# Order of the last expert's output tiles in a mixture-of-experts kernel

### What is the reference?

```python
capacity = int(CAP_RATIO * N / E)          # 307 of N = 2048 tokens, E = 8
logits = xf @ Wg
scores, idx = jax.lax.top_k(logits, TOP_K) # TOP_K = 2
weights = jax.nn.softmax(scores, axis=-1)
...
for k in range(TOP_K):
    ...
    xg = xpad[buf]
    h = jnp.einsum('ecd,edh->ech', xg, W1)           # D = 192, 2H = 1024
    act = h[..., :H] * jax.nn.silu(h[..., H:])
    ye = jnp.einsum('ech,ehd->ecd', act, W2)
    ...
    out = out.at[buf.reshape(-1)].add((w_buf[..., None] * ye).reshape(E * capacity, D), mode='drop')
```

### What was edited?

Only the last expert changes. Its output tiles 0 and 1 are computed between block 5 and block 6 (`EARLY = 6`), on all three engines. After block 7, tiles 2 and 3 are each accumulated over hidden blocks 0 to 2 first, and then each over hidden block 3; tile 4 follows whole. The five tiles use banks 4, 5, 6, 7, 0 in place of 4, 5, 2, 3, 4, and tile 4 no longer waits for tile 0's `y`. The other experts keep their order and banks.

```diff
@@ -293,6 +293,7 @@
         HI_AT = {0: 0, 2: 1, 3: 2, 5: 3, 6: 4}
         LO_AT = {1: 0, 3: 1, 4: 2, 6: 3}
         BLOCKS = [(c, j) for c in range(2) for j in range(NH)]
+        EARLY = 6
 
 
         REST_B = 2 * P
@@ -304,6 +305,7 @@
             return FRONT_TILES, SLOT_TILES, FRONT_TILES * P, USED, bank[6], REST_B
 
         Y_BANK = [4, 5, 2, 3, 4]
+        Y_BANK_LAST = [4, 5, 6, 7, 0]
 
         def load_w1(queue, e, b):
             w1e = w1[bass.ds(e, 1), :, :].rearrange("e k n -> (e k) n")
@@ -634,8 +636,22 @@
                     s.wait_ge(act_ready, HT * e + n + 1)
                     nc.scalar.copy(ah[:, j, lo:hi], act[n % 3][:, 0:hi - lo]).then_inc(a_hi, 1)
 
+                def half_y(t):
+
+                    s.wait_ge(y_done, SLOT_TILES * e + t + 1)
+                    if t >= 2 or not first:
+                        s.wait_ge(y_ready, SLOT_TILES * e + t - 1)
+                    m = min(P, USED - t * P)
+                    home = (Y_BANK_LAST if last else Y_BANK)[t]
+                    nc.scalar.activation(y_part[t % 2][0:m, :], bank[home][0:m, C:2 * C], ACT.Copy,
+                                         scale=wt[b][0:m, t:t + 1]).then_inc(y_half, 1)
+
                 for n, (c, j) in enumerate(BLOCKS):
                     lo, hi = CHUNKS[c]
+                    if last and n == EARLY:
+                        s.wait_ge(wt_ready, e + 1)
+                        half_y(0)
+                        half_y(1)
                     s.wait_ge(h_done, HT * e + n + 1)
                     if n >= 2 or not first:
                         s.wait_ge(act_ready, HT * e + n - 1)
@@ -653,27 +669,19 @@
                             s.wait_ge(y_done, SLOT_TILES * e)
                         split_hi(half if b == 0 else half + 1, 1 - b, HI_AT[n])
                 hidden_hi(HT - 1)
-
-                def half_y(t):
-
-                    s.wait_ge(y_done, SLOT_TILES * e + t + 1)
-                    if t >= 2 or not first:
-                        s.wait_ge(y_ready, SLOT_TILES * e + t - 1)
-                    m = min(P, USED - t * P)
-                    nc.scalar.activation(y_part[t % 2][0:m, :], bank[Y_BANK[t]][0:m, C:2 * C], ACT.Copy,
-                                         scale=wt[b][0:m, t:t + 1]).then_inc(y_half, 1)
+                if last:
+                    for t in range(2, SLOT_TILES):
+                        half_y(t)
+                    return
 
                 s.wait_ge(wt_ready, e + 1)
-                if not last:
-                    slots_hi(e + 1, 0)
+                slots_hi(e + 1, 0)
                 half_y(0)
                 half_y(1)
-                if not last:
-                    slots_hi(e + 1, 1)
+                slots_hi(e + 1, 1)
                 for t in range(2, SLOT_TILES):
                     half_y(t)
-                if not last:
-                    split_hi(half if b == 0 else half + 1, 1 - b, PIECES - 1)
+                split_hi(half if b == 0 else half + 1, 1 - b, PIECES - 1)
 
             experts(s, expert)
 
@@ -902,8 +910,22 @@
                     V.tensor_tensor(al[:, j, lo:hi], act[n % 3][:, 0:hi - lo], ah[:, j, lo:hi].bitcast(F32),
                                     ALU.subtract).then_inc(a_lo, 1)
 
+                def take_y(t):
+                    v.wait_ge(y_done, SLOT_TILES * e + t + 1)
+                    m = min(P, USED - t * P)
+                    home = (Y_BANK_LAST if last else Y_BANK)[t]
+                    v.wait_ge(y_half, SLOT_TILES * e + t + 1)
+                    V.scalar_tensor_tensor(out=y[0:m, t, :], in0=bank[home][0:m, 0:C],
+                                           scalar=wt[b][0:m, t:t + 1], in1=y_part[t % 2][0:m, :],
+                                           op0=ALU.mult, op1=ALU.add).then_inc(y_ready, 1)
+
                 for n, (c, j) in enumerate(BLOCKS):
                     lo, hi = CHUNKS[c]
+                    if last and n == EARLY:
+                        v.wait_ge(wt_ready, e + 1)
+                        v.wait_ge(added, 16 * SLOT_TILES * e)
+                        take_y(0)
+                        take_y(1)
                     if n >= 3 or not first:
                         v.wait_ge(a_lo, HT * e + n - 2)
                     v.wait_ge(sil_ready, HT * e + n + 1)
@@ -926,20 +948,12 @@
 
                 v.wait_ge(wt_ready, e + 1)
 
-                def take_y(t):
-                    v.wait_ge(y_done, SLOT_TILES * e + t + 1)
-                    m = min(P, USED - t * P)
-                    v.wait_ge(y_half, SLOT_TILES * e + t + 1)
-                    V.scalar_tensor_tensor(out=y[0:m, t, :], in0=bank[Y_BANK[t]][0:m, 0:C],
-                                           scalar=wt[b][0:m, t:t + 1], in1=y_part[t % 2][0:m, :],
-                                           op0=ALU.mult, op1=ALU.add).then_inc(y_ready, 1)
-
+                if last:
+                    for t in range(2, SLOT_TILES):
+                        take_y(t)
+                    return
                 if not first:
                     v.wait_ge(added, 16 * SLOT_TILES * e)
-                if last:
-                    for t in range(SLOT_TILES):
-                        take_y(t)
-                    return
                 slots_lo(e + 1, 0)
                 take_y(0)
                 take_y(1)
@@ -1133,11 +1147,33 @@
             turn_rows(0, 0, 0, 0)
 
             def expert(e, half, b, first, last):
+                def out_tile(t, at=range(NH)):
+                    m = min(P, USED - t * P)
+                    if t == 0:
+                        pe.wait_ge(w_lo, PIECES * (e + 1))
+                    pe.wait_ge(a_lo, HT * e + (NH if (t + 1) * P <= CHUNK else NH + at[-1] + 1))
+                    if t == 0 and not first:
+                        pe.wait_ge(y_ready, SLOT_TILES * e)
+                    if t == SLOT_TILES - 1 and not last:
+                        pe.wait_ge(y_ready, SLOT_TILES * e + 1)
+                    acc = bank[(Y_BANK_LAST if last else Y_BANK)[t]][0:m, 0:2 * C]
+                    cols = slice(t * P, t * P + m)
+                    for j in at:
+                        T.matmul(acc, ah[:, j, cols], w_2[b][:, j, :, :].rearrange("p h n -> p (h n)"),
+                                 start=(j == 0), stop=(j == NH - 1))
+                        mm = T.matmul(acc[:, 0:C], al[:, j, cols], w_2[b][:, j, 0, :],
+                                      start=False, stop=(j == NH - 1), skip_group_check=True)
+                    if at[-1] == NH - 1:
+                        mm.then_inc(y_done, 1)
+
                 pe.wait_ge(w_lo, PIECES * e + W1_PIECES)
                 for n, (c, j) in enumerate(BLOCKS):
                     lo, hi = CHUNKS[c]
                     if first and n == 2:
                         turn_rows(0, 0, 0, 1)
+                    if last and n == EARLY:
+                        out_tile(0)
+                        out_tile(1)
                     if n >= 2 or not first:
                         pe.wait_ge(act_ready, HT * e + n - 1)
                     if n == 1 and not first:
@@ -1158,31 +1194,18 @@
                         mm = T.matmul(o, lo_b[b][:, cols], x_b[:, lo:hi], start=False, stop=True)
                     mm.then_inc(h_done, 1)
 
-                def out_tile(t):
-                    m = min(P, USED - t * P)
-                    if t == 0:
-                        pe.wait_ge(w_lo, PIECES * (e + 1))
-                    pe.wait_ge(a_lo, HT * e + (NH if (t + 1) * P <= CHUNK else HT))
-                    if t == 0 and not first:
-                        pe.wait_ge(y_ready, SLOT_TILES * e)
-                    if t == SLOT_TILES - 1:
-                        pe.wait_ge(y_ready, SLOT_TILES * e + 1)
-                    acc = bank[Y_BANK[t]][0:m, 0:2 * C]
-                    cols = slice(t * P, t * P + m)
-                    for j in range(NH):
-                        T.matmul(acc, ah[:, j, cols], w_2[b][:, j, :, :].rearrange("p h n -> p (h n)"),
-                                 start=(j == 0), stop=(j == NH - 1))
-                        mm = T.matmul(acc[:, 0:C], al[:, j, cols], w_2[b][:, j, 0, :],
-                                      start=False, stop=(j == NH - 1), skip_group_check=True)
-                    mm.then_inc(y_done, 1)
-
-                if not last:
-                    nxt = half if b == 0 else half + 1
-                    turn_rows(e + 1, nxt, 1 - b, 0)
+                if last:
+                    out_tile(2, range(NH - 1))
+                    out_tile(3, range(NH - 1))
+                    out_tile(2, [NH - 1])
+                    out_tile(3, [NH - 1])
+                    out_tile(4)
+                    return
+                nxt = half if b == 0 else half + 1
+                turn_rows(e + 1, nxt, 1 - b, 0)
                 out_tile(0)
                 out_tile(1)
-                if not last:
-                    turn_rows(e + 1, nxt, 1 - b, 1)
+                turn_rows(e + 1, nxt, 1 - b, 1)
                 for t in range(2, SLOT_TILES):
```

### Where does the old version spend its time?

One profiled execution on the slowest core, in us unless ns is written; L12 is line 12 of the kernel. 1 busy time (PEld: TensorE's weight loads), 2 busy tenths in 40 slices (PEclk: granted clock), 3 DMA queues, 4 the chain that ended last, 5 costly groups with the idle time before them and its releaser, 6 DMA issues.

```text
span 227.8 us, 4487 instructions
## 1 busy us (share of the span) xinstructions
PE 205.6 (90%) x1351; PEld 188.7 (83%) x1351; DVE 160.3 (70%) x509; ACT 128.4 (56%) x320; POOL 118.6 (52%) x130
## 2 busy tenths in 40 slices
PE   7998799879847999999999999999999999999930
PEld 2785599764416999999999999999999999999920
DVE  2663999988713599588598678679678868956520
ACT  2353764463301676587578578577568658745510
POOL 5102122100077264885887787687687683185184
PEclk9999999965995999999999999999999999999995
DMA  6638366779623292593395486287278253034043
GB/s 210 179 112 233 83 171 197 180 189 295 184 69 100 72 286 76 82 277 96 42 262 129 57 219 169 50 195 191 55 144 233 69 52 31 0 36 49 0 47 41
DMA packets 28015, 29.40 MB, mean 129 GB/s; under 512 B 6915, under 2 KB 24544, under 8 KB 28000
## 3 DMA queue, kind: packets, MB, share of 16 engines
q1 hardware_dynamic: 18656, 17.28, 25.7%
q0 software_dynamic: 7680, 9.05, 23.6%
q10 hardware_dynamic: 1664, 2.88, 4.7%
HBM read 19.86 MB, written 9.35 MB: 128 GB/s over the span
## 4 chain that ended last, share of the span: by engine, by line
PE 74%; DVE 9%; DMA 6%; POOL 4%; ACT 3%; issue 2%; SPq 1%; POOLq 0%; DVEq 0%; ACTq 0%
PE low L1173 6%; PE bank L1173 5%; PE first L1157 4%; PE first L1154 4%; PE first L1150 4%; PE first L1158 4%; PE first L1151 4%; PE low L1157 4%; PE low L1158 4%; PE low L1151 4%; PE low L1154 4%; PE low L1150 4%; PE first L967 3%; PE both L1173 3%; PE low L1175 2%; PE bank L1175 2%
## 5 line engine op out<-in xcount | busy, mean ns | idle before, releaser
L500 POOL DMA_INDIRECT out<-y,goal x40 | 65.9, 1648 | 36.6 <-DVE y L933 27.4
L480 POOL DMA_INDIRECT rows<-rows_dram,source x40 | 42.3, 1058 | 35.9 <-DMA rows_dram<-row 18.9
L902 DVE TENSOR_TENSOR al<-act,ah 128x308 fp32r<-128x308 f32 x64 | 30.1, 471 | 1.0
L635 ACT CAST ah<-act 128x308 fp32r<-128x308 f32 x64 | 28.4, 443 | 1.8 <-DVE act L910 1.8
L910 DVE TENSOR_TENSOR act<-low,sil 128x308 f32<-128x308 f32 x32 | 15.3, 479 | 12.0 <-ACT sil L642 11.9
L642 ACT ACTIVATE sil<-first 128x308 f32<-128x308 f32 x32 | 13.7, 428 | 16.4 <-PE first L1158 15.3
L642 ACT ACTIVATE sil<-low 128x308 f32<-128x308 f32 x32 | 13.7, 429 | 13.3 <-PE low L1158 12.4
L910 DVE TENSOR_TENSOR act<-first,sil 128x308 f32<-128x308 f32 x32 | 15.3, 479 | 7.6 <-ACT sil L642 6.8
L1150 PE MATMUL first<-xh_a,hi_a 128*128 128x308 f32 x64 | 20.1, 314 | 0.7 <-ACT xh_a L625 0.7
L1157 PE MATMUL first<-x_b,hi_b 128*128 128x308 f32 x64 | 20.1, 313 | 0.0
L1154 PE MATMUL first<-xl_a,hi_a 128*128 128x308 f32 x64 | 19.9, 311 | 0.1
(11 more groups left out here) (172 smaller groups left out, 563.0 us busy)
## 6 DMA issues: line engine op xcount, KB each, us to landing
raw_b<-w SPq DMA_DIRECT2D x12, 256.0 KB, 3.8
raw_a<-w SPq DMA_DIRECT2D x6, 512.0 KB, 5.3
raw<-w SPq DMA_DIRECT2D x6, 384.0 KB, 6.2
gram_dram<-gram SPq DMA_DIRECT2D x8, 230.0 KB, 2.9
xt<-x_tokens SPq DMA_DIRECT2D x4, 384.0 KB, 4.5
out<-xt SPq DMA_DIRECT2D x4, 384.0 KB, 4.7
rows_dram<-row SPq DMA_DIRECT2D x3, 386.0 KB, 3.5
raw_b<-w ACTq DMA_DIRECT2D x4, 256.0 KB, 3.9
```

The lines of the kernel that those rows point to most:

```text
L480: G.indirect_dma_start(out=rows[b][:, t, :], out_offset=None, in_=rows_dram, in_offset=bass.IndirectOffsetOnAxis(ap=source[:, n:n + 1], ax ...
L500: nc.gpsimd.indirect_dma_start(out=out, out_offset=bass.IndirectOffsetOnAxis(ap=goal[0:m, n:n + 1], axis=0), in_=y[0:m, t, :], in_offset=N ...
L635: nc.scalar.copy(ah[:, j, lo:hi], act[n % 3][:, 0:hi - lo]).then_inc(a_hi, 1)
L902: V.tensor_tensor(al[:, j, lo:hi], act[n % 3][:, 0:hi - lo], ah[:, j, lo:hi].bitcast(F32), ALU.subtract).then_inc(a_lo, 1)
```

### How fast was the old version?

| | |
|---|---|
| time, median of 3 | 227.65 us (227.59 to 231.21) |
| profiled execution | 229.64 us, span 227.8 us |
| PE busy | 205.6 us (90%) |
| DVE busy | 160.3 us (70%) |
| ACT busy | 128.4 us (56%) |
| POOL busy | 118.6 us (52%) |
| in 201.00 to 212.50 us (last expert's blocks) | PE 11.50 us busy, granted clock 1.00 |
| in 212.50 to 218.20 us (its output tiles) | PE 5.68 us busy, granted clock 1.00 |
| in 218.20 to 227.80 us | PE 0.00 us, POOL 5.71 us busy |

### Faster or slower?

The edit cost 0.81% of the run time.

The changed kernel took 231.15 us, median of 23 runs (228.81 to 234.03), beside 230.61 us for the kernel before (227.41 to 232.4, 23 runs as well). The ratio is 1.0081, with a 95% interval of 1.0043 to 1.0119: slower, within 2%. The runs of one kernel lie up to 5 us apart, so the traces are compared from a fixed point inside them: the start of the first matmul of the last expert's block 0 (200.91 us before, 200.51 us after). A distance is a time counted from this point. The medians and ranges are of all executions, while a ratio with its interval compares only the fast ones, those within 1.5% of the fastest of their own kernel, so it is not 231.15 / 230.61 = 1.0023.

What follows compares the result with a forecast made beforehand. The prediction took GpSimd's chain of five scatter-adds to bound the end: tile 2's result at 219.7 us, GpSimd at 220.5 us, two more stores at 1.87 us each, fifth at 224.25 us. It predicted 228.7 us, range 227.9 to 229.2 us.

Steps and rivals of the forecast that it cites:

- The first store: End of span, GpSimd: tile 0's scatter-add could start near 212.7 us instead of 215.72 us, 3 us earlier.
- the sum: Last expert: tile 2 starts at 209.51 + 0.2 + 2.28 + 2.82 + 1.65 = 216.5 us; fifth store 1.05 us later.
- The wait behind block 7: TensorE before tile 2's first piece: nothing to do until block 6's low part is ready, about 1.65 us.
- the fifth store: Last scatter-add on GpSimd: starts at 224.25 us instead of 223.21 us, 1.05 us later.
- The wait for block 3's low part: TensorE ahead of the early tiles, which need that part for tile 0: 0.2 us.
- The two tiles: Early tiles 0 and 1 on TensorE, from about 209.7 us: 2.28 us.
- tile 2's result: Behind block 7: 2.35 us after tile 2's start, plus 0.86 us for three pairs of tile 3; at 219.7 us.
- the level that the sum was added to: Whole kernel: time of the kernel before, taken as 227.65 us, the median of three runs.

### Why the time was missed, and why the mechanism held

**The main cause of the outcome.** The last expert's stretch grew by 1.20 us (26.89 to 28.09 us from its first matmul to the end of the span) because TensorE, with tiles 0 and 1 done early, had nothing to run behind block 7 and waited 1.48 us for block 6's low part. Tile 2 so started 2.02 us later (15.72 us instead of 13.70 us from that matmul; most of the rest is a wait of 0.27 us ahead of the early tiles), and its result took 0.92 us longer, as three pairs of tile 3's matmuls now stood inside it. Before, its store, the third of five that GpSimd issues in order, had stood 1.71 us in the queue (219.47 - 216.96 - 0.80 us); 2.02 + 0.92 - 1.71 = 1.23 us is what was left, and it started at 19.79 us instead of 18.56 us. The fourth and fifth followed at the usual pace, so the span ended as much later. With only the two tiles put back behind the blocks, new banks kept and tiles 2 and 3 still accumulated in two pieces, the end came at 26.84 us; with one of the two put back, at 27.02 and 26.91 us in two measurements.

**The first store came forward nearly as forecast, and that was worth nothing.** The prediction had it start near 212.7 us in the trace of the kernel before, 3 us earlier, which is 11.8 us behind the last expert's first matmul. It started 12.12 us behind it, against 14.81 us before, so 2.7 us earlier: the early tiles began 0.07 us later than the sum had them, and the way from their first matmul to the store took 3.25 us instead of 3.0 us. The stores are a queue with a pace of 1.87 us, and the fifth sets the end; an early first store helps only if the later results keep up. The third result was late, and GpSimd idled 4.08 us before it.

**The wait behind block 7 was as forecast.** The prediction let tile 2 wait for block 6's low part, 1.65 us from the time at which TensorE could have issued it. From block 7's last matmul at 214.45 us (the next would have followed near 214.6 us) to tile 2 at 216.23 us it was about 1.6 us; the profile counts 1.48 us, from the end of the matmul. Its root is the order of operations. Block 6's cast stands behind block 7's SiLU on ScalarE, and its low part behind block 7's product on VectorE. Moving the early tiles one block later, with that order kept, left the wait at 1.49 us; moving the cast and low part of block 6 ahead as well removed it, and the end came at 26.57 us from the first matmul instead of 27.81 us. That is 0.32 us ahead of the kernel before in the traces, which the ratio of 0.9993 (0.9949 to 1.0037) can't confirm. With the early tiles where the change has them, the new order was not tried. The Trainium skill, "Trainium Architecture — The Big Picture", section "Inside one NeuronCore", says that each engine has its own instruction stream and that they meet only at semaphores; the traces of these last two kernels agree: with the tiles in the same place, and only the cast and the low part of block 6 moved within their streams, TensorE's wait behind block 7 went from 1.49 us to nothing, so the low part of block 6 was late by its place in two streams and not by its data. A wait of 0.40 us for block 7's own low part was left.

**The sum in the last expert was a little small.** The prediction had the fifth store, and with it the end, 1.05 us later; the store came 1.23 us and the end 1.20 us later. Two terms ahead of tile 2 account for most of it. The wait for block 3's low part ahead of the early tiles was put at 0.2 us: block 6 started 8.60 us after the first matmul before the change, the early tiles 8.87 us after it now, so it was 0.27 us. The two tiles were put at 2.28 us and took 211.74 - 209.38 = 2.36 us. Together 0.15 us. From its first matmul tile 2's result took 219.50 - 216.23 = 3.27 us instead of the 3.21 us of the sum (2.35 and 0.86).

**The step that failed is the level that the sum was added to.** The prediction took 227.65 us, the median of three runs, as the time of the kernel before and wrote 228.7 us with a range of 227.9 to 229.2 us. Over 23 runs the kernel before had a median of 230.61 us and a spread from 227.41 to 232.4 us, so the level was 2.96 us too low, while the change in the last expert was 0.15 us off; the three runs had two of the fastest four. The measured 231.15 us lies above the whole range for that reason. The hint was at hand: the third run was 231.21 us, and the profiled execution, from which every term was read, 229.64 us. From that execution the measured step leads to the changed kernel's profiled one: 229.64 + 1.20, less 0.40 us as the last expert was reached sooner, is 230.44 us, and 230.38 us was measured. A range of 1.3 us around a sum of differences can't hold a level that moves by 3 us. As a ratio, 228.7 / 227.65 = 1.0046, the forecast is inside the measured interval (1.0043 to 1.0119), near its lower end; the measured 1.0081 itself lies above the range's upper end, 229.2 / 227.65 = 1.0068.

**What stays open.** 1.20 us are 0.5% of 230.61 us. The medians of 23 runs each differ by less, 0.54 us or 0.2%, and the measured ratio, 1.0081, says more. Its interval includes 0.5%, so nothing else has to be found in the change, but it is not shown that nothing is there. The ratios wander more than their intervals say: with tile 0 alone early, the same program gave 1.0108 on one chip (6 runs) and 0.9973 on another (12 runs). The size of the loss, 1.20 us, rests on one trace of each kernel, read from the last expert's first matmul on, and not on the ratio.

**What the pieces and the banks did.** With tiles 0 and 1 early, the pieces let TensorE start 0.6 us sooner (1.48 us of waiting against 2.09 us), but three pairs of tile 3's matmuls (one on the high part, one on the low part) stood inside tile 2, and whole tiles ended the span 0.23 us sooner (27.86 against 28.09 us). The new banks were not tried alone; with banks and pieces kept and the two tiles back behind the blocks, the end came at 26.84 us against 26.89 us, so together they did nothing for the time there.

### What carries over to other kernels?

Work that an engine does behind the last block can be what hides the other engines' last steps. Before such filler, work that only has to be done at some time, is moved forward, look at what the next work then waits for, and in what order the engines reach it. At the end of a kernel with a paced queue of stores, compute the time of the last store, not of the first; the first store can be moved forward for nothing while one in the middle is late. Where the runs of a kernel spread by more than the change is worth, predict the ratio, take the level from all executions in hand, and compare traces from a fixed point ahead of the change.

### What did the runs show of the hardware?

- One kernel's executions spread over 5 us, while the stretch behind the last expert's first matmul repeats to 0.2 us: 26.89 us before, and 26.84, 26.91 and 27.02 us in three traces of kernels whose third to fifth stores came as before. The spread lies further ahead still: from the first expert's first store to the last expert's first matmul all eight traces have 110.7 or 110.8 us, but that store starts at 89.4 to 90.5 us in seven of them and at 93.0 us in the one with a span of 231.5 us. In that one the granted clock was 0.83, 0.83 and 0.74 in 20 to 40, 40 to 60 and 60 to 80 us; in the kernel before it was 1.00, 0.74 and 0.83, and in both it was 1.00 from 80 to 200 us. In 25 recorded executions of the changed kernel the mean granted clock was 0.934 in the two with the longest spans (231.9 and 232.1 us) and 0.960 to 0.962 in those with spans of 227.0 to 229.0 us. What makes it vary was not tried.
- GpSimd took a fresh result late: from the end of `y` to the start of the store passed 0.82 us (211.39 + 0.42 to 212.63 us) and 0.80 us (219.08 + 0.42 to 220.30 us), while back to back the stores started 0.30 us after one another's end. By these two figures, as an estimate, a result disturbs GpSimd's pace unless it is there 0.5 us (0.80 - 0.30) before the store in front of it ends.
- The stores' issue, not their transfer, set the pace of the last three: 1.56 to 1.62 us of GpSimd each and 0.30 us between, while a store of the changed kernel took 3.5 us or more from issue to landing. The Trainium skill, "Perfetto Trace Analysis", section "What "DMA-bound" means", names the issuing engine's sequencer track, solid with DMA slices whose window is descriptor generation, as one of the bounds of a DMA-bound kernel; the traces agree for the last three stores of every kernel, which have only 0.30 us between them.
- A wait of 1.48 us of TensorE did not lower its granted clock: 1.00 in 212.50 to 216.20 us and in 216.20 to 219.80 us.
